# Expert numbers of the routed tiles loaded behind a weight part's issue, and three moves in attention's opening

## The edit

The loops of the routed tiles on VectorE and ScalarE load one expert's number at their start instead of four. The other three are loaded one in each tile, behind the issue of the up weight's part. In attention's opening, GpSimd normalises batch 0's landmark scores ahead of the sum of batch 0's bias, and adds batch 1's bias at the start of the first pass of the chain's loop. TensorE issues eight filling products instead of three ahead of the turn of the maxima, and computes batch 0's second step of score maxima ahead of the turned scores instead of behind them.

```diff
@@ tile_vector (VectorE) @@
                 low_weights("WU", ex[u + 1], 2 * t + 3, (2 * u) % 3)
+                if len(ex) < u + 3:
+                    ex.append(expert(t + 2))
@@ VectorE's loop @@
             with dve.Fori(1, TILES3 - UNR) as it:
-                ex = [None] + [expert(it * UNR + u) for u in range(1, UNR + 2)]
+                ex = [None, expert(it * UNR + 1)]
                 for u in range(UNR):
                     tile_vector(it, u, ex)
@@ attention_pool (GpSimd) @@
             batch_normalise(1)
+            s2_normalise(0)
             add_bias(0)
-            add_bias(1)
-            s2_normalise(0)
             batch_root(2)
             batch_normalise(2)
             chain_w(0, 0)
 
             for b in range(NG):
                 old, nxt, far, ln = b - 1, b + 1, b + 2, b + 3
+                if b == 0:
+                    add_bias(1)
                 if exists(far):
                     add_bias(far)
                 chain_w(b, 1)
@@ attention_tensor (TensorE) @@
             turn(1, 0)
             turn(1, 1)
-            fill(1, 3)
+            fill(1, 8)
             pe.wait_ge(att["s3m"], count("s3m", 0, 4))
             turn_nm3(0)
...
             project_qk(1, 0)
+            pe.wait_ge(att["s1m"], count("s1m", 0, 1))
+            first_s1_max(1)
             pe.wait_ge(s_picks, 5)
             pe.wait_ge(att["s2s"], count("s2s", 0, 1))
             s3_turned(0, 0)
-            pe.wait_ge(att["s1m"], count("s1m", 0, 1))
-            first_s1_max(1)
             project_qk(1, 1)
```

## What the kernel has to compute

```python
x = x + 0.5 * ffn(layernorm(x), ...)      # shared SwiGLU + routed SwiGLU
x = x + attention(layernorm(x), Wk, Wq, Wv, Wo, bo)
x = x + 0.5 * ffn(layernorm(x), ...)

# ffn
shared_out = swiglu(x, shared_gate, shared_up, shared_down)
logits = x @ gate_w.T
top_id, score = argmax(logits), sigmoid(max(logits))
xs = x * score[:, None]
for e in range(8):                        # routed: each token through its own expert
    acc += swiglu(where(top_id == e, xs, 0), r_gate[e], r_up[e], r_down[e])

# attention, 16 heads of 16, 64 landmarks for each sequence of 512
s1, s2, s3 = softmax(q @ k_l.T), softmax(q_l @ k_l.T), softmax(q_l @ k.T)
z = moore_penrose_pinv(s2, 6)
out = (s1 @ (z @ (s3 @ v))) @ Wo + bo
```

## Where the time went without the edit

| | |
|---|---|
| median of 3 runs | 1117.53 us (1116.5 to 1119.56) |
| the profiled execution: its own time, its span | 1114.59 us, 1112.8 us |
| TensorE matmul busy | 1070.7 us, 96% of the span |
| VectorE busy | 736.2 us, 66% |
| ScalarE busy | 553.9 us, 50% |
| GpSimd busy | 533.2 us, 48% |
| mean granted TensorE clock | 0.995 of full speed |

### One profiled run, no edit

The page is one execution under the profiler, slowest core; times in us unless marked ns, Lnnn a source line. Parts: engine busy times, 40 slices in busy tenths (PEclk is TensorE's granted clock), DMA queues, the critical chain, the costliest instruction groups (busy, mean ns, idle before and its releaser), DMA issues.

```text
span 1112.8 us, 29681 instructions
## 1 busy us (share of the span) xinstructions
PE 1070.7 (96%) x11327; PEld 853.0 (77%) x11328; DVE 736.2 (66%) x1384; ACT 553.9 (50%) x920; POOL 533.2 (48%) x746
## 2 busy tenths in 40 slices
PE   8999999999999999999999999899999999999996
PEld 6788887888876677767777777768888887788864
DVE  5736756776664586878878878765347566767752
ACT  4344335666654455456456455343433255666641
POOL 5720554666665562452553541327201726766662
PEclk8999999999999999999999999999999999999999
DMA  7263035232224320000000000105241242322232
GB/s 266 76 261 156 19 122 179 70 125 68 74 67 157 89 76 3 2 4 3 3 4 3 3 3 3 41 2 212 92 170 39 76 157 76 128 74 70 67 110 79
DMA packets 41172, 89.77 MB, mean 81 GB/s; under 512 B 5844, under 2 KB 30551, under 8 KB 40032
## 3 DMA queue, kind: packets, MB, share of 16 engines
q1 hardware_dynamic: 30416, 62.68, 15.9%
q0 software_dynamic: 10368, 25.19, 7.3%
q10 hardware_dynamic: 272, 0.26, 0.1%
HBM read 65.04 MB, written 26.21 MB: 82 GB/s over the span
## 4 chain that ended last, share of the span: by engine, by line
PE 76%; DVE 13%; ACT 4%; issue 3%; DMA 2%; POOL 1%; ACTq 0%; DVEq 0%; POOLq 0%
PE PS L1996 15%; PE PS L1907 12%; PE PS L2010 10%; PE PS L1923 7%; PE PS L2003 3%; PE PS L2135 3%; PE PS L1838 2%; PE PS L2022 2%; PE PS L2255 2%; PE PS L2268 2%; PE PS L1941 2%; DVE A_NM L919 2%; ACT XNT L1412 1%; DVE A_NM L926 1%; PE PS L1934 1%
## 5 line engine op out<-in xcount | busy, mean ns | idle before, releaser
L1996 PE MATMUL PS<-WHL,XGH 128*128 128x512 f32 x528 | 182.3, 426 | 0.7 <-DVE WHL L780 0.6
L1741 POOL TENSOR_TENSOR A_W<-A_XC,CB 128x256 f32<-128x256 f32 x86 | 61.6, 736 | 150.1 <-DVE A_XC L1024 150.1
L2010 PE MATMUL PS<-WD,XNT 128*128 x528 | 126.7, 383 | 0.7 <-DVE HSB L839 0.7
L1308 ACT ACTIVATE XNT<-PS,SCORES 128x512 f32<-128x512 f32 x72 | 49.6, 689 | 140.6 <-PE PS L1996 117.0
L1647 POOL DMA_INDIRECT X<-xs_dram,WHO x72 | 91.3, 1269 | 55.2 <-issue 26.6
L1641 POOL TENSOR_SCALAR XNT<-WD 128x128 f32<-128x128 f32 x64 | 52.0, 831 | 129.3 <-DVE WD L656 129.3
L1996 PEld LDWEIGHTS PS<-WHL,XGH 128*128 128x128 f32 x528 | 94.1, 189 | 17.5 <-issue 1.5
L2010 PEld LDWEIGHTS PS<-WD,XNT 128*128 128x128 f32 x528 | 95.2, 190 | 13.9 <-issue 2.5
L1923 PE MATMUL PS<-SDH,HHL 128*128 128x256 f32 x512 | 103.5, 286 | 2.2 <-DVE X L710 2.0
L1996 PE MATMUL PS<-WHL,XGL 128*128 128x512 f32 x264 | 104.5, 396 | 0.0
L727 DVE TENSOR_TENSOR HHL<-HSB,HHL 128x512 fp32r<-128x512 f32 x64 | 45.7, 714 | 78.5 <-ACT HHL L1269 78.5
(11 more groups left out here) (308 smaller groups left out, 2622.4 us busy)
## 6 DMA issues: line engine op xcount, KB each, us to landing
xs_dram<-WG SPq DMA_DIRECT2D x16, 512.0 KB, 3.0
WU<-in_r_up SPq DMA_DIRECT2D x2, 4096.0 KB
shared_dram<-X SPq DMA_DIRECT2D x16, 512.0 KB, 3.1
WG<-in_r_gate SPq DMA_DIRECT2D x2, 4096.0 KB
WD<-in_r_down SPq DMA_DIRECT2D x4, 2048.0 KB
X<-in_x SPq DMA_DIRECT2D x7, 512.0 KB, 9.4
X<-mid_dram SPq DMA_DIRECT2D x7, 512.0 KB, 3.9
X<-in_r_gate SPq DMA_DIRECT2D x6, 512.0 KB
```

The source lines that it names most:

```text
L1308: act.activation(B["RS"][:, u * F:(u + 1) * F], banks[1 + u % 2][:], ACT.Silu, scale=B["SCORES"][:, bass.ds(t if tile is None else tile, 1 ...
L1741: pool.tensor_tensor(B["W"][:].rearrange("p (a m) -> p a m", m=M)[:, part, :], B["XC"][b % 2][:].rearrange("p (a w) -> p a w", w=XW)[:, pa ...
L1996: ins = pe.matmul(banks[bank][:], tok, w[:, k * F:(k + 1) * F], start=(k == 0 and i == 0), stop=(k == KD - 1 and i == 2))
L2010: ins = pe.matmul(banks[7][:, 0:D], B["HT"][:, u * F + f * P:u * F + (f + 1) * P], B["WD"][:, bass.ds(ex * (KF * D) + f * D, D)], start=(f ...
```

## Forecast, written ahead of the run

The prediction took TensorE, busy for 96% of the span, to bound the kernel. From 1117.5 us it took 4.4 us off in the routed rounds and added 0.4 us in attention: 1113.5 us, range 1111.5 to 1117.3.

## Timing with the edit

The edit hardly moved the run time (-0.30%).

| | before | after |
|---|---|---|
| median of 20 runs each | 1115.11 us | 1112.07 us |
| ratio, with its 95% interval | | 0.9970 (0.9960 to 0.9981) |
| span of the profiled execution | 1112.8 us | 1108.5 us |
| TensorE matmul busy | 1070.7 us | 1069.5 us |
| mean granted TensorE clock | 0.995 | 0.995 |

The kernel is 0.3% faster, about 3.3 us. The first three runs of the kernel before, which the prediction started from, lay above its later median (1117.53 against 1115.11 us). One of the 20 runs of the kernel before took 2628.02 us, which the median does not feel.

What follows compares the result with a forecast made beforehand.

Steps and rivals of the forecast that it cites:

- attention's part: Attention's opening: ten more filling passes at 0.14 us exceed the 0.34 us gap, costing 0.4 us net once.
- the loads' part: Routed loops: with one load left at the boundary the stall goes; sixteen rounds at 0.30 us, counted as 4.4 us.
- the slower case of the prediction: Routed tiles: a load holds VectorE's sequencer until the weight part ends, each round stalls three times; 1126 us, chance 0.08.
- the one from the late gather to the stall: Routed rounds: the next gather, issued late at 279.88, stalls the transposes at 283.27; about 0.5 us earlier removes it.

## Afterwards

### Why the prediction was right in its time and wrong in its reasons

The forecast was 1113.5 us: 1117.5 us of the kernel before, -4.4 us in the routed tiles and +0.4 us in attention. The time is 1112.07 us, 0.30% under the kernel before, within the range. That it came so near is luck, as neither term came out and their errors have opposite signs: attention's part, forecast as a small cost, made the whole measured gain (0.9962 of the time by itself, about 4 us), and the loads' part showed none in the times.

**The main cause is where TensorE's instructions stand.** The five filling products that attention's opening gained are 20 instructions, and they push all later ones of TensorE 20 places on. With 20 semaphore increments in their place, and nothing else changed, the kernel took 0.9978 of the time of the kernel before (0.9964 to 0.9992); with attention's other moves and without the added filling it took 0.9996 (0.9982 to 1.0010); with all of attention's moves and without the loads' change 0.9962 (0.9948 to 0.9976). In the kernel before TensorE stops for 1.17 and 0.98 us in the middle of 16 small products in batches 2 and 5, with nothing in the program to wait for, always after the ninth and the fourteenth. These stops, 0.7 to 1.2 us long, are in all four profiled kernels in which TensorE's later instructions stand as before (the old places) and in none of the four in which 20 more stand ahead of them (the new places). Other groups of small products show such stops too: with the old places one or two of 0.5 to 1.7 us in the products of the denominators, with the new places one of 0.5 to 0.85 us after the 61st of 64, in three of four profiles, and shorter ones of 0.3 to 0.4 us elsewhere. Attention's chain of products behind the opening takes 332.1 to 336.1 us with the old places and 328.3 to 331.2 us with the new ones; less the estimate for stretches at the lower clock, 332.1 to 332.7 and 328.3 to 329.7 us.

By the traces, what TensorE waits for in these stops is its own instructions. The profile of the kernel before lists an instruction queue with 84 packets and 1.38 MB, 16.4 KB each, and the trace holds the time of every packet. In batch 2 a packet ends at 527.78 us and TensorE resumes at 529.15, 1.37 us later; in batch 5 it is 655.98 and 657.46. The eight profiles have 20 stops of more than 0.3 us in runs of like products without a wait between attention's opening and the second feed-forward layer. Each of them ends 1.32 to 1.54 us behind the end of such a packet, and within a profile they lie multiples of 256 instructions apart in TensorE's records, to within one. Which instructions a packet brings the trace does not say. The Trainium skill's page "Runtime: NRT & Kernel Launch", section "Instruction fetch mechanics", says that an engine's instructions come in blocks of 16 KiB, 256 instructions, and that crossing into the next block is mostly hidden. The traces agree with the block in size and in distance, and with the rest too: of 58 packets between 400 and 750 us of the kernel before, three end in such a stop.

**The step that failed first: attention as a cost of 0.4 us.** The prediction counted the time by which more filling delays the turn of the maxima, and no effect behind it. The local sum was about right. The turn of the maxima moved back by 0.6 us, and 0.2 us of that was left at the chain's first product. But the sum ended there, as if work could only matter where it stands. The chain behind it became about 3 us shorter.

**The second: 0.30 us for each of 16 routed rounds, 4.4 us.** The prediction had four loads at the loop's start make a round's first tile late on VectorE, so that a gather is issued late and TensorE stalls at its rows; with the loads behind the weight part the gather would come 0.5 us earlier and the stall would go. The lateness is as it said. Four more loads at the loop's start raised VectorE's idle time from 2.36 to 4.83 us, so a load costs about 0.62 us, and the kernel took 1145.73 us in its one run. With the loads behind the weight part the product came on time, the idle time being 1.52 us, and the loads delayed nothing, so the slower case of the prediction, in which a load holds VectorE up until the part is done, did not come.

The step that failed is the one from the late gather to the stall. In the kernel before the late gather began at 279.88 us, and TensorE used its rows at 283.27, 3.39 us later. A gather that nothing holds takes 1.01 us, and its rows could be used about 1.9 us behind its end, 2.9 us together: late as it was, it would have been in time. But it took 1.51 us and ended at 281.39, because it began while VectorE was at its up weight part:

```profile
279.29 1.22 DVE L780 TENSOR_TENSOR WHL<-WU,WHL 128x1024 fp32r<-128x1024 f32 x1
```

The gathers of the kernel before that began 0.03 us or more behind the start of such a part, and within it, all ended 0.87 to 0.89 us behind its end, early or late in it (279.29 + 1.22 + 0.88 = 281.39). The part belongs to the round's second tile, which was not late, so a gather 0.5 us earlier, at 279.38, would have met it too and gained nothing. The run with four more loads does not show the path by the gather either: there TensorE waited in the round that was read for VectorE itself, 0.77 us for the late product and 0.81 us for the weight part behind it. So the change moved the gathers and did not free them: 25 of 72 took more than 1.2 us before, 21 after. In the stretch that was read a round went from 15.84 to 15.69 us and not to 15.54, three undisturbed tiles. Taken over all profiles, the routed halves were 1.3 us shorter in sum with VectorE's loads moved (156.6 and 159.2 us on average of two) than with them in place (157.6 and 159.5 us on average of four), or an estimated 1.7 us without the stretches at the lower clock; with the loads in place the first half alone ranges from 157.0 to 158.3 us.

In the kernel after, the gathers that began 0.03 us or more behind the start of the part ended 0.87 to 0.89 us behind its end and took up to 2.06 us. Those that began less than 0.03 us behind it took 1.0 us, and the part 1.23 to 1.28 us instead of 1.22. The token rows could be used about 1.9 us behind the end of the gather's instruction (269.10 to 271.00 us in one round), so a gather that ended late stopped TensorE. With each gather of the kernel after issued ahead of the fetch of the residual rows, and so clear of the weight part, gathers took 1.0 us (three of 72 more than 1.2), the round 15.56 us, and the kernel 0.9912 of the time of before (0.9897 to 0.9927). The Trainium skill's page "SBUF — State Buffer", section "SBUF: two separate sides", says that VectorE, with two SBUF inputs, and GpSimd share a pair of ports under an exclusive lock that the first to start keeps for its whole instruction. The trace agrees for VectorE's part, which a gather that comes behind it has to wait out. It differs for the gather: in the kernels before and after, weight parts that began 0.03 to 1.0 us behind the start of a gather or fetch, while it still ran, took 1.23 us at most and did not wait for its end.

**What stays open.** VectorE's loads alone were expected to give 0.27% and took 1.0012 of the time (0.9998 to 1.0027), though their profile shows a first routed half that is 1.3 us shorter. That profile also has 6.8 us at half clock in the chain, behind a stop of 1.73 us, and 3.4 us at half clock in the second routed half. The estimated loss, 3.4 and 1.7 us, is most of the 4.0 us by which its chain is longer than that of the kernel before, and more than the 0.9 us by which its second half is. Whether the loads' change brings this about or one execution differs from another in it is not known. The whole change (0.9970) is no faster than attention's moves alone (0.9962), so no gain of the loads can be claimed from the times. The earlier gather was measured only together with the loads' change, so what either would give alone there is open, and so is what the five filling products give without attention's other moves. ScalarE's loads were not run by themselves.

### What to carry to other kernels

Instructions added to a long unrolled stream move everything behind them, and an engine that issues many short products can stop or not stop by 1 us far from the edit: before a gain is put down to an edit's work, time the same number of idle instructions in its place. An "issue" stop in the middle of a run that has no wait, at the same product in every profile and some 1.4 us behind a packet of the instruction queue, is the sign to look for. And where taking away a delay moves a GpSimd transfer, look at which VectorE instruction it then meets: whether a gather began less or more than 0.03 us behind a weight part decided about a microsecond here, and moving it within the part changed nothing.

### What the runs showed of the hardware

- A load of a number from memory into a VectorE register cost about 0.62 us at the loop's start, and nothing visible behind the issue of a 1.22 us instruction.
- TensorE stopped for 0.3 to 1.7 us within runs of small products without a wait, at places that lie multiples of 256 instructions apart and that 20 more instructions shifted. It went on 1.32 to 1.54 us behind the end of a packet of 16,384 bytes on the instruction queue.
- After stops of 1.7 us (at 580 us in the kernel with VectorE's loads alone) and of 1.30 us (in the opening with the increments) the granted clock fell to its lower level, for 6.8 and 3.4 us. Not every such wait brought this: the kernel before waited 1.85 us for gathered rows at 925.4 us, and the clock stayed up.
- A GpSimd gather took 1.0 us alone and up to 2.06 us when it began 0.03 us or more behind the start of a VectorE instruction with two SBUF inputs; it then ended 0.87 to 0.89 us behind that instruction's end. The VectorE instruction lost 0.06 us at most where the gather came first.
